# A two-layer graph network on one core: the adjacency of layer 0 turned two groups ahead, six one-hot tiles on GpSimd, the last attention turned through two PSUM banks

## The chip, the cores and the metric

One core of one Trainium2 chip runs the program. The metric is the device time of one execution in microseconds (us). TensorE (PE, with its weight loads shown as PEld), VectorE (DVE), ScalarE (ACT) and GpSimd (POOL) each run their own instruction list; SyncE (SP) issues DMAs. The engines wait for one another through semaphores.

## What is computed

The inputs are `x` (4096 rows of 512) and `adj` (4096 x 4096 zeros and ones, about four ones in a thousand beside the diagonal). Cut to what matters, the reference does:

```
h  = max(layernorm(x), 0)
mx = h @ W[head];  t = mx . a_dst          # 8 heads of 64
x  = x + softmax over adj of (s_i + t_j) applied to mx           # layer 0
h  = max(layernorm(x), 0)
q, k, v = h @ Wqs, h @ Wks, h @ Wvs                              # 8 heads of 64
x  = x + sum over heads of softmax(q k^T / 8, masked by adj, own column + 0.01) v Wo   # layer 1
```

In layer 0 the term `s_i` falls out of the softmax, so a row's sum needs only the ones of `adj` and `exp(t_j)`: it is `adj @ (exp(t) * mx)` divided by `adj @ exp(t)`.

## The kernel before, in words

The work is cut into NT = 32 tiles of 128 rows and runs in four blocks one after the other, each closed by a barrier of all engines.

**Values of layer 0** (`gat_values`, to about 151 us) computes `exp(t) * mx` for all rows, in a high and a low float16 part (`emx`).

**Sums of layer 0** (`gat_attention`, lines 548 to 790, about 151 to 680 us). For each of the 32 row tiles, a 128 x 4096 strip of `adj` is loaded (`rows`, line 685, issued by ACT), cast to zeros and ones in bfloat16 by DVE (`cast_rows`, line 717) and turned by PE, one 128 x 128 block at a time, with a matmul against the identity and ten more columns (`turn`, line 645). The 32 blocks of a strip go in NG = 6 groups, five of six blocks and one of two, through two PSUM buffers (`psT[:, g % 2]`). ACT copies each turned group to SBUF (`colsT`, `evacuate`, line 682). DVE reads the ten extra columns from the same PSUM buffer (`read_words`, line 726: packed adjacency bits and flags for layer 1) and raises `words_read`, which frees the buffer. PE then multiplies each turned block with `emx`, four matmuls of 260 columns for each block (line 669), into `psO`. When a strip is summed, DVE divides, adds `x`, and takes the statistics of the next layer norm (`finish`, line 738).

The order is written out by hand and the same on all engines: a loop over tiles `t`, and in it over groups `g`. At step (t, g) PE turns group g of tile t + 1 and then sums group g of tile t. So the whole of tile 0 (32 blocks) is turned in a prologue, before the first sum. DVE, at the same step, reads the words of group g of tile t + 1 and casts group g of tile t + 2; `finish(t)` comes behind the last group. The last two tiles are written out on their own.

At the end of the block the weights of layer 1 are made ready. SP (`load_ahead`, line 617) waits until all strips are cast, since the weights take the space of `rows`, then loads four tiles of layer-0 output and twelve pieces of the weights Wks, Wqs, Wvs. ACT (line 702) waits until all blocks are turned, since one of the halves takes the space of the cast strips, and writes the high float16 half of each of the three weights; DVE (`split_ahead`, line 769) writes the low halves. In DVE's list this stands ahead of `finish` of the last tile.

**Projection** (`project`, lines 1260 to 1719, about 680 to 1026 us) computes q, k and v in 96 outputs (o = 0 to 95, four PSUM banks in turn: PE may begin output o once DVE has made the low part of o - 4). Woven in is the list of keys for each row tile T: a one-hot tile of 33 x 128 x 128 (`hot`) is compared into being, and PE multiplies it with the key codes (`find`, line 1442). Tiles with T % 4 == 3 are compared by GpSimd, 33 instructions each (line 1419); the other 24 by DVE, one instruction each (line 1669, `spot`). A one-hot tile T is due behind output 26 + 35 T // 16, `find(T)` four outputs later, `name(T)` (DVE, lines 1680 and 1681) five later; what is due behind output 95 comes at the end. SP stores the finished rows (line 1396) and waits for all stores at the end of the block.

**Gathered attention** (`gathered_attention`, lines 1722 to 2180, from 1026 us) goes through 32 query tiles of 17 units each. The attention of tile T - 1 is turned by PE within tile T, in two parts of 256 columns (`turn_att`, line 1887), both through bank 1 of `psK`; ACT takes the high half of a part (`att_high`, line 1985), DVE the low half (`att_low`, line 2091), and the second part's turn waits for the first part's low half. Then PE multiplies with Wo (`project` of that block, line 1920). For the last tile these steps stand alone behind the loop, and nothing else uses bank 0 of `psK` then.

Of the kernel before, what the change touches and what calls it, by code (L numbers as in the profile page):

```python
# [547 lines left out]
def gat_attention(nc, sh, x, adj, emx, mv1, x1D, bits, seen, least, wk, wq, wv, pre, c):  # L548
# [8 lines left out]
    TG = 2 * IN_BANK  # L557
    NG = -(-NT // TG)
    GT = 4
    assert NG % 2 == 0  # L560
    with ExitStack() as ctx:
        s = Scope(nc, ctx, "ga")
# [44 lines left out]
        def by_bank(a, g, n):  # L607

            return a.rearrange("p (b m) c -> p b m c", m=min(IN_BANK, n))

        @block.sync
        def _(sp):
            for k in range(2):
                sp.dma_start(xt[:, k, :], x[k * P:(k + 1) * P, :]).then_inc(x_in[k], 16)
                sp.sem_inc(x1_out[k], 16)

            def load_ahead():
                sp.wait_ge(cast, NG * NT)
                for k in range(2):
                    sp.wait_ge(x1_out[k], 48)  # L620
                sp.dma_start(pre.h0, x1D[0:GT * P, :].rearrange("(t p) d -> p t d", p=P)).then_inc(h_in, 16)
                for n, m in ((1, wk), (0, wq), (2, wv)):
                    for j in range(sh.DC):
                        sp.dma_start(pre.w[:, n, j, :].rearrange("p (h d) -> p h d", h=H),
                                     m[:, j * P:(j + 1) * P, :].rearrange("h p d -> p h d")).then_inc(w_in[n], 16)

            def step(i, last):
                if last:
                    load_ahead()
                for k in range(2):  # L630
                    t = 2 * i + k
                    sp.wait_ge(x1_ready, t + 3)
                    sp.dma_start(x1D[ds(t * P, P), :], x1[:, k, :]).then_inc(x1_out[k], 16)
                    if not last:
                        sp.dma_start(xt[:, k, :], x[ds((t + 2) * P, P), :]).then_inc(x_in[k], 16)

            in_pairs(sp, NT // 2, step)
            for k in range(2):
                sp.wait_ge(x1_out[k], 16 * (NT // 2) + 16)

        @block.tensor
        def _(pe):
            pe.sem_inc(summed, 2)

            def turn(t, k, g):
                pe.wait_ge(cast, NG * t + g + 1)
                pe.wait_ge(words_read, NG * t + g + 1)
                pe.sem_inc(waited, 1)
                a, b = group(g)
                for j in range(a, b):  # L650
                    m = j - a
                    last = nc.tensor.matmul(psT[:, g % 2, m // IN_BANK, m % IN_BANK * TC:(m % IN_BANK + 1) * TC], rows01[:, k, j * P:(j + 1) * P], c.turner[:],  # L652
                                            start=m % IN_BANK == 0, stop=m % IN_BANK == IN_BANK - 1 or j == b - 1, skip_group_check=True)
                last.then_inc(turned, 1)

            def step(i, last):
                for k in range(2):
                    t = 2 * i + k
                    for g in range(NG):
                        if not (last and k == 1):  # L660
                            turn(t + 1, 1 - k, g)
                        pe.wait_ge(cols_ready, NG * t + g + 1 + 2)
                        if g == 0:
                            pe.wait_ge(x1_ready, t + 1)
                        pe.sem_inc(waited, 1)
                        for j in range(*group(g)):
                            for b in range(2):
                                for q in range(2):
                                    mm = nc.tensor.matmul(psO[:, k, b, 0:sh.GC], colsT[:, k, j * P:(j + 1) * P],  # L669
                                                          emx[:, j, q, b * sh.GC:(b + 1) * sh.GC],  # L670
                                                          start=j == 0 and q == 0, stop=j == NT - 1 and q == 1)
                    mm.then_inc(summed, 1)

            for g in range(NG):
                turn(0, 0, g)
            in_pairs(pe, NT // 2, step)

        @block.scalar
        def _(act):
            act.sem_inc(cols_ready, 2)  # L680

            def evacuate(t, k, last):
                if not last:
                    act.wait_ge(cast, NG * t + NG)
                    act.dma_start(rows[:, k, :], adj[ds((t + 2) * P, P), :]).then_inc(rows_in[k], 16)
                for g in range(NG):
                    if g == 0:
                        act.wait_ge(summed, t + 1)
                    act.wait_ge(turned, NG * t + g + 1)
                    act.sem_inc(waited, 1)  # L690
                    a, b = group(g)
                    nc.scalar.activation(by_bank(colsT[:, k, a * P:b * P].rearrange("p (j c) -> p j c", c=P), g, b - a), turned_tiles(g, 0, P), ACT.Copy).then_inc(cols_ready, 1)  # L692

            def step(i, last):
                for k in range(2):
                    evacuate(2 * i + k, k, last)

            in_pairs(act, NT // 2, step)
            act.wait_ge(eps_set, 1)
            act.wait_ge(stats_done, GT + 2)  # L700
            nc.scalar.activation(pre.rstd[:, 0:GT], mv1[:, 0:GT, 1], ACT.Sqrt, bias=eps[:]).then_inc(std_done, 1)
            act.wait_ge(turned, NG * NT)
            for n in (1, 0, 2):
                act.wait_ge(w_in[n], 16 * sh.DC)
                nc.scalar.activation(pre.w16[n][:, 0], pre.w[:, n], ACT.Copy, scale=W_SCALE).then_inc(w_hi, 1)
            act.wait_ge(norm_ready, 1)
            act.wait_ge(h_in, 16)
            for g in range(GT):
                nc.scalar.activation(pre.h0[:, g, :], pre.h0[:, g, :], ACT.Relu, bias=pre.shift[:, g:g + 1], scale=pre.rstd[:, g:g + 1])

        @block.vector
        def _(dve):
# [1 line left out]
            dve.sem_inc(x1_ready, 2)  # L714
            dve.sem_inc(stats_done, 2)

            def cast_rows(t, k, g, first=False):
                if not first:
                    if g == 0:
                        dve.wait_ge(rows_in[k], (t - k) * 8)  # L720
                    dve.wait_ge(turned, NG * (t - 2) + g + 1)
                    dve.sem_inc(waited, 1)
                cols = slice(group(g)[0] * P, group(g)[1] * P)
                nc.vector.tensor_scalar(rows01[:, k, cols], rows[:, k, cols], 0.0, None, ALU.is_gt).then_inc(cast, 1)

# [31 lines left out]
            def step(i, last):  # L757
                for k in range(2):
                    t = 2 * i + k
                    for g in range(NG):  # L760
                        if not (last and k == 1):
                            read_words(t + 1, g)
                        if not last:
                            cast_rows(t + 2, k, g)
                    if last and k == 1:
                        split_ahead()
                    finish(t, k)
# [10 lines left out]

            nc.vector.memset(eps[:], EPS).then_inc(eps_set, 1)
            dve.sem_inc(cast, NG)  # L780
            for g in range(NG):
                read_words(0, g)
                cast_rows(1, 1, g, True)
            in_pairs(dve, NT // 2, step)

            dve.wait_ge(stats_done, NT + 2)
# [473 lines left out]
def project(nc, sh, x1D, wo, wo16, mv1, qD, rowD, bits, seen, key_at, own_at, fits, pre, c):  # L1260
# [12 lines left out]
    with ExitStack() as ctx:  # L1273
# [61 lines left out]
        LAST = NGR * OUTS - 1  # L1335
        TURN_AT = (7, 8, 9, 10)
        CENTRE_AT = 2
        WO_HIGH, WO_LOW = 3 * OUTS + 4, 4 * OUTS + 4
        COUNT_AT = 14
        COUNTED = 16  # L1340
# [13 lines left out]

        def on_pool(T):

            return T % 4 == 3

        def dve_turn(T):

            return 3 * (T // 4) + T % 4

        def hot_of(T):

# [357 lines left out]
def gathered_attention(nc, sh, qD, rowD, key_at, own_at, fits, wo16, x1D, out, scale, least, flags, c):  # L1722
# [26 lines left out]
    with ExitStack() as ctx:  # L1749
# [72 lines left out]
        def key_bank(j):  # L1822

            return turn_place(j) % 2 if j >= TURN_AHEAD else j % 2

        def score_bank(u):

            return (u + (u > 13)) % 2
# [43 lines left out]
        def _(pe):  # L1872
# [12 lines left out]
                tr.then_inc(turned, 1)  # L1885

            def turn_att(T, part):
                if part == 0:
                    pe.wait_ge(att_ready, T)
                    pe.wait_ge(keys_ready, T * SL if isinstance(T, int) and T == NT else T * SL + 10)  # L1890
                else:
                    pe.wait_ge(att_lo, 2 * T + 1)
                to = psK[:, 1, 0:2 * AC].bitcast(F32)
                pe.sem_inc(waited, 1)
                for m in range(AC // P):
                    tr = nc.tensor.transpose(to[:, m * P:(m + 1) * P], att[:, part * AC + m * P:part * AC + (m + 1) * P], c.ident[:])  # L1896
# [68 lines left out]
        def _(act):  # L1965
# [19 lines left out]
            def att_high(T, part):  # L1985
                act.wait_ge(att_turned, 2 * T + part - 1)
                act.sem_inc(waited, 1)
                nc.scalar.activation(attT[:, 0, part * AC:(part + 1) * AC], psK[:, 1, 0:2 * AC].bitcast(F32), ACT.Copy).then_inc(att_hi, 1)

            def step(T, first, last):  # L1990
                for u in range(NU):
# [24 lines left out]
        def _(dve):  # L2016
# [74 lines left out]
            def att_low(T, part):  # L2091
                dve.wait_ge(att_hi, 2 * T + part - 1)  # L2092
                dve.sem_inc(waited, 1)
                cols = slice(part * AC, (part + 1) * AC)
                nc.vector.tensor_tensor(attT[:, 1, cols], psK[:, 1, 0:2 * AC].bitcast(F32), attT[:, 0, cols], ALU.subtract).then_inc(att_lo, 1)  # L2095

            def finish(T):
                dve.wait_ge(projected, T + 1)
# [678 lines left out]
```

## Time and profile before

| what | value |
|---|---|
| device time, median of 3 runs | 2041.98 us (2041.7 to 2043.12) |
| the profiled execution's own time | 2038.59 us |
| its span, first to last instruction | 2036.3 us |
| busy: PE, DVE, ACT, POOL | 94%, 69%, 55%, 35% of the span |
| mean granted TensorE clock | 0.974 of full speed |

The profiled execution is one run; 2.29 us of its time lie outside the span. A busy share is a mean over four blocks with different limits. Rows of a timeline give the start in us from the span's first instruction, the duration, the engine, the line of the kernel, the operation, output and inputs, and in brackets how long the engine stood idle before and what ended it. Instructions of a kind that follow one another are merged into one row with their count (x12). A row of the windows gives a stretch, its length, then the busy us and the instructions that began in it for PE, PEld, DVE, ACT and POOL, then the granted TensorE clock (1.00 is 2.4 GHz, 0.50 is 1.2 GHz), the DMA share and GB/s.

### The profile page before, as it was taken

To read this page: it belongs to the slowest core of one execution; us is meant where nothing else is said; L and a number is where in the kernel's file an instruction comes from. 1 tells how busy PE (TensorE), PEld (TensorE's weight loads), DVE (VectorE), ACT (ScalarE), POOL (GpSimd) and SP (SyncE) were. 2 spreads that over 40 slices of the span, in tenths; PEclk is the share of its full clock that TensorE was granted. 3 is DMA by queue.
4 is the path that set the end of the run, shared out by engine and by line. 5 is a ranking of instruction groups with operands and counts; after the bars stand their busy time and mean duration, and the time that the engine had idled before them with its cause. 6 is when DMAs were issued, how large, how long until landed. Compare 5 with 4: busy or idle time off the path is not lost. (4 is left out here: it accounts for less than half of the span.)

```text
span 2036.3 us, 79662 instructions
## 1 busy us (share of the span) xinstructions
PE 1906.7 (94%) x30479; PEld 1523.0 (75%) x30479; DVE 1402.9 (69%) x3305; ACT 1115.9 (55%) x1631; POOL 721.6 (35%) x748
## 2 busy tenths in 40 slices
PE   6979999999999898988959999999999999999995
PEld 3548888888888544544548888888888888888884
DVE  7564445544444668878537888888888888888884
ACT  4653222222223332322147788778778778878873
POOL 1000000000000009999954444444444444444440
PEclk9998999999999899989969999999999999999998
DMA  5115444444444633322288899999999999989991
GB/s 191 45 41 193 155 154 157 169 173 169 155 154 130 160 131 102 100 84 74 84 288 289 302 320 307 302 320 322 299 310 323 306 307 322 311 298 321 319 294 42
DMA packets 166189, 434.19 MB, mean 213 GB/s; under 512 B 63075, under 2 KB 67172, under 8 KB 162022
## 3 DMA queue, kind: packets, MB, share of 16 engines
q0 software_dynamic: 64512, 266.10, 37.9%
q1 hardware_dynamic: 93126, 103.19, 16.0%
q10 hardware_dynamic: 8480, 63.97, 8.8%
q8 instruction: 43, 0.70, 0.2%
q14 instruction: 28, 0.23, 0.0%
HBM read 389.02 MB, written 44.18 MB: 213 GB/s over the span
## 5 line engine op out<-in xcount | busy, mean ns | idle before, releaser
L1836 POOL DMA_INDIRECT gt_kv<-key_value_rows,all_key_at x448 | 448.4, 1001 | 511.9 <-PE gt_psO L1937 503.2
L669 PE MATMUL ga_psO<-l_emx,ga_colsT 128*128 128x260 f16 x4096 | 485.0, 274 | 0.0
L1969 ACT ACTIVATE gt_kT<-gt_psK 128x1024 f16<-128x1024 f16 x448 | 458.7, 1024 | 19.6 <-PE gt_psK L1884 18.8
L669 PEld LDWEIGHTS ga_psO<-l_emx,ga_colsT 128*128 128x128 bf16 x4096 | 390.1, 97 | 54.0
L1976 ACT ACTIVATE gt_e<-gt_psS 128x512 f32<-128x512 f32 x544 | 325.3, 598 | 183.9 <-PE gt_psS L1917 155.1
L1917 PEld LDWEIGHTS gt_psS<-gt_q,gt_kT 128*128 128x128 f16 x8704 | 329.2, 98 | 68.6 <-issue 1.1
L2070 DVE TENSOR_TENSOR gt_weight<-gt_e,gt_weight 128x512 f16<-128x512 f32 x544 | 373.7, 687 | 3.8
L1917 PE MATMUL gt_psS<-gt_q,gt_kT 128*128 128x64 f16 x8704 | 344.1, 193 | 0.0
L692 ACT ACTIVATE ga_colsT<-ga_psT 128x768 bf16<-128x768 f32 x192 | 141.6, 739 | 369.5 <-PE ga_psT L652 320.5
L1936 PE MATMUL gt_psO<-gt_kv,gt_weight 128*128 128x65 f16 x4352 | 335.8, 193 | 6.2 <-issue 4.5
L1937 PE MATMUL gt_psO<-gt_kv,gt_weight 128*128 128x64 f16 x4352 | 336.4, 193 | 0.0
L2065 DVE CAST gt_weight<-gt_e 128x512 f16<-128x512 f32 x544 | 233.9, 430 | 147.9 <-ACT gt_e L1976 106.4
L1936 PEld LDWEIGHTS gt_psO<-gt_kv,gt_weight 128*128 128x128 f16 x4352 | 297.2, 98 | 3.3 <-issue 3.3
L1419 POOL TENSOR_SCALAR pj_hot<-all_slot_of,pj_slot 128x128 f16<-128x128 f16 x264 | 263.1, 1015 | 78.7 <-DVE pj_slot L1648 78.7
L1937 PEld LDWEIGHTS gt_psO<-gt_kv,gt_weight 128*128 128x128 f16 x4352 | 283.0, 97 | 4.2 <-issue 3.5
L1884 PE MATMUL gt_psK<-all_ident,gt_kv 128*128 128x128 f16 x3584 | 276.2, 220 | 10.4 <-DMA gt_kv<-key_value_rows,all_key_at 9.8
L1411 POOL MEMSET pj_no_row<- 1x2320 f16 x1 | 2.0, 2021 | 644.2 <-POOLq L105 644.2
L1884 PEld LDWEIGHTS gt_psK<-all_ident,gt_kv 128*128 128x128 f16 x3584 | 209.3, 98 | 11.4 <-issue 11.4
L1914 PE MATMUL gt_psS<-gt_mask,all_mask_ident 128*128 128x512 f16 x544 | 206.5, 380 | 10.4 <-issue 10.1
L731 DVE CAST adj_bits<-ga_psT 128x48 f32 (+1 forms) x192 | 38.5, 201 | 240.8 <-ACT ga_colsT L692 230.2
L152 PE MATMUL pj_psP<-pre_big,pj_hT 128*128 128x512 f16 x768 | 180.0, 385 | 0.0
L152 PEld LDWEIGHTS pj_psP<-pre_big,pj_hT 128*128 128x128 f16 x768 | 75.3, 99 | 86.3 <-issue 6.1
(194 smaller groups left out, 1996.8 us busy)
## 6 DMA issues: line engine op xcount, KB each, us to landing
pre_big<-in_adj ACTq DMA_DIRECT2D x30, 2048.0 KB
key_value_rows<-pj_row SPq DMA_DIRECT2D x32, 516.0 KB, 2.8
gt_q<-query_tiles SPq DMA_DIRECT2D x128, 128.0 KB
ga_xt<-in_x SPq DMA_DIRECT2D x32, 256.0 KB
x<-ga_x SPq DMA_DIRECT2D x32, 256.0 KB
pre_big<-x SPq DMA_DIRECT2D x8, 1024.0 KB, 5.5
query_tiles<-pj_query SPq DMA_DIRECT2D x64, 128.0 KB, 2.5
gt_xt<-x SPq DMA_DIRECT2D x32, 256.0 KB
```

The lines of the kernel that those rows point to most:

```text
L152: mm = nc.tensor.matmul(out, a[:, p], b[:, q], start=not begun and j == 0 and k == 0, stop=j == n - 1 and k == 2)
L669: mm = nc.tensor.matmul(psO[:, k, b, 0:sh.GC], colsT[:, k, j * P:(j + 1) * P], emx[:, j, q, b * sh.GC:(b + 1) * sh.GC], start=j == 0 and q ...
L1419: eq = nc.gpsimd.tensor_scalar(hot_of(T)[:, j, :], c.slot_of[:], slot[:, T, j:j + 1], None, ALU.is_equal)
L1836: nc.gpsimd.indirect_dma_start(out=kv[:, j, :], out_offset=None, in_=rowD, in_offset=bass.IndirectOffsetOnAxis(ap=key_at[:, T, j:j + 1], a ...
L1884: tr = nc.tensor.transpose(psK[:, key_bank(j), h * P:(h + 1) * P], kv[:, j, h * P:(h + 1) * P], c.ident16[:])
L1917: mm = nc.tensor.matmul(psS[:, bank, h, :], kT[:, j % KEYS, h * P:(h + 1) * P], q[:, half, h, part, :], start=False, stop=part == 1, skip_ ...
L1936: nc.tensor.matmul(to, of, kv[:, j, v0 + dh:v0 + dh + OC], start=u == FIRST[half] and h % HB == 0, stop=False, skip_group_check=True)
L1937: mm = nc.tensor.matmul(to[:, 0:dh], of, kv[:, j, v0:v0 + dh], start=False, stop=u == LAST[half], skip_group_check=True)
L1969: nc.scalar.activation(kT[:, j % KEYS, :], psK[:, key_bank(j), :], ACT.Copy).then_inc(keys_ready, 1)
L1976: nc.scalar.activation(e[:, u % RING], psS[:, score_bank(u)], ACT.Exp, scale=scale / W_SCALE).then_inc(exp_done, 1)
L2065: nc.vector.tensor_copy(weight[:, u % WEIGHTS, :, 0, :], e[:, u % RING]).then_inc(hi_done, 1)
L2070: nc.vector.tensor_tensor(weight[:, u % WEIGHTS, :, 1, :], e[:, u % RING], weight[:, u % WEIGHTS, :, 0, :], ALU.subtract).then_inc(lo_done, 1)
```

## The change

Three edits. In layer 0 a constant LEAD = 2 says how many groups the turn runs ahead of the sum; `ahead(t, k, g)` names the group that is LEAD groups behind (t, g) in the order of work. At step (t, g) PE turns that group, DVE reads its words and casts the same group of the tile after it. The prologue turns two groups. In the projection GpSimd keeps its one-hot tiles only below T = 24. In the gathered attention the second part of the last tile is turned into bank 0 and does not wait for the first part's low half.

```
@@ gat_attention
+    LEAD = 2
+        def ahead(t, k, g):
+            return (t, k, g + LEAD) if g + LEAD < NG else (t + 1, 1 - k, g + LEAD - NG)
         def _(pe):
             pe.sem_inc(summed, 2)
+            pe.sem_inc(turned, 2 * NG)
                     for g in range(NG):
-                        if not (last and k == 1):
-                            turn(t + 1, 1 - k, g)
+                        if not (last and k == 1 and g + LEAD >= NG):
+                            turn(*ahead(t, k, g))
-            for g in range(NG):
+            for g in range(LEAD):
                 turn(0, 0, g)
# ACT
-                    act.wait_ge(turned, NG * t + g + 1)
+                    act.wait_ge(turned, NG * t + g + 1 + 2 * NG)
-            act.wait_ge(turned, NG * NT)
+            act.wait_ge(turned, NG * NT + 2 * NG)
# DVE
-            def cast_rows(t, k, g, first=False):
-                if not first:
-                    if g == 0:
-                        dve.wait_ge(rows_in[k], (t - k) * 8)
-                    dve.wait_ge(turned, NG * (t - 2) + g + 1)
-                    dve.sem_inc(waited, 1)
+            def cast_rows(t, k, g):
+                if g == 0:
+                    dve.wait_ge(rows_in[k], (t - k) * 8 + 16)
+                dve.wait_ge(turned, NG * t + g + 1)
+                dve.sem_inc(waited, 1)
                     for g in range(NG):
-                        if not (last and k == 1):
-                            read_words(t + 1, g)
-                        if not last:
-                            cast_rows(t + 2, k, g)
+                        end = last and k == 1
+                        if not (end and g + LEAD >= NG):
+                            at, kt, gt = ahead(t, k, g)
+                            read_words(at, gt)
+                            if not (end or last and g + LEAD >= NG):
+                                cast_rows(at + 1, 1 - kt, gt)
-            for g in range(NG):
+            for k in range(2):
+                dve.sem_inc(rows_in[k], 16)
+            for g in range(LEAD):
                 read_words(0, g)
-                cast_rows(1, 1, g, True)
+                cast_rows(1, 1, g)
@@ project
+        POOL_TILES = 24
         def on_pool(T):
-            return T % 4 == 3
+            return T % 4 == 3 and T < POOL_TILES
         def dve_turn(T):
-            return 3 * (T // 4) + T % 4
+            return sum(1 for U in range(T) if not on_pool(U))
@@ gathered_attention
+        def att_bank(T, part):
+            return 0 if isinstance(T, int) and T == NT and part == 1 else 1
             def turn_att(T, part):
+                end = isinstance(T, int) and T == NT
-                else:
+                elif not end:
                     pe.wait_ge(att_lo, 2 * T + 1)
-                to = psK[:, 1, 0:2 * AC].bitcast(F32)
+                to = psK[:, att_bank(T, part), 0:2 * AC].bitcast(F32)
```

`att_high` and `att_low` read from the same `att_bank`.

## Rows read from the trace of the kernel before

**Rows 1.** Busy time by engine in a stretch of layer 0's sums (windows)

```profile
300.00:450.00 150.00, 150.00 (x1492) 132.95 (x1490) 74.08 (x278) 41.10 (x56) 0.00 (x0) 1.00 0.43 157
```

**Rows 2.** Timeline, PE at the start of layer 0's sums

```profile
153.70 1.58 PE L652 MATMUL ga_psT<-all_turner,pre_big 128*128 128x138 bf16 x12 [0.84 <-issue]
...
158.75 0.85 PE L652 MATMUL ga_psT<-all_turner,pre_big 128*128 128x138 bf16 x6 [1.56 <-DVE adj_seen L733]
...
159.39 4.81 PE L669 MATMUL ga_psO<-l_emx,ga_colsT 128*128 128x260 f16 x24
```

**Rows 3.** The same stretch by busy time and granted clock (windows, columns as in rows 1)

```profile
163.00:164.00 1.00, 1.00 (x9) 0.78 (x8) 0.00 (x0) 0.00 (x0) 0.00 (x0) 0.78 0.96 410
```

**Rows 4.** Timeline, one tile in the steady part of layer 0's sums

```profile
617.94 0.45 PEld L652 LDWEIGHTS ga_psT<-all_turner,pre_big 128*128 128x128 bf16 x6
...
620.22 0.56 DVE L724 TENSOR_SCALAR pre_big<-pre_big 128x768 bf16<-128x768 f32 x1
...
627.00 0.21 PEld L652 LDWEIGHTS ga_psT<-all_turner,pre_big 128*128 128x128 bf16 x2
...
628.00 0.45 PEld L652 LDWEIGHTS ga_psT<-all_turner,pre_big 128*128 128x128 bf16 x6
...
628.83 0.21 DVE L743 RECIPROCAL ga_rsum<-ga_psO 128x8 f32 x1
...
632.11 0.21 DVE L731 CAST adj_bits<-ga_psT 128x48 f32 x1 [0.16 <-issue]
```

**Rows 5.** Timeline, the last two tiles of layer 0's sums

```profile
647.86 0.41 SPq L621 DMA_DIRECT2D pre_big<-x  x1
...
659.21 0.21 PEld L652 LDWEIGHTS ga_psT<-all_turner,pre_big 128*128 128x128 bf16 x2
...
659.44 15.24 PE L669 MATMUL ga_psO<-l_emx,ga_colsT 128*128 128x260 f16 x136
...
663.65 4.52 DVE L777 SCALAR_TENSOR_TENSOR pre_big<-pre_big 128x2048 f16<-128x2048 f32 x2
...
668.57 1.91 ACT L705 ACTIVATE pre_big<-pre_big 128x2048 f16<-128x2048 f32 x1 [2.72 <-DMA pre_big<-in_L_gnn_Wvs]
...
674.71 0.21 DVE L743 RECIPROCAL ga_rsum<-ga_psO 128x8 f32<-128x8 f32 x1 [1.91 <-PE ga_psO L669]
```

**Rows 6.** Waits in the projection and just behind it (us in total, times, longest)

```profile
PE pj_psI L1454 <- POOL pj_hot L1419: 23.5, 5, 7.9
```

**Rows 7.** DVE's one-hot tiles by their line (ns min/median/max, first and last start)

```profile
L1669 DVE TENSOR_TENSOR pj_hot<-all_slot_of,pj_slot x24: 4539/4568/4746, 767.9 to 1006.4; 128x4224 f16<-128x4224 f16 x24
```

**Rows 8.** Timeline, the end of the projection

```profile
1011.62 7.34 SPq L1396 DMA_DIRECT2D key_value_rows<-pj_row  x4
1011.84 0.69 DVE L1700 SCALAR_TENSOR_TENSOR pj_row<-pj_psP,pj_row 128x512 f16<-128x512 f32 x1
...
1017.92 0.69 DVE L1700 SCALAR_TENSOR_TENSOR pj_row<-pj_psP,pj_row 128x512 f16<-128x512 f32 x1 [1.75 <-ACT pj_row L1541]
...
1023.63 0.20 PE L1454 MATMUL pj_psI<-pre_big,pj_hot 128*128 128x14 f16 x1 [5.48 <-POOL pj_hot L1419]
...
1024.86 0.15 DVE L1681 COPY all_own_at<-pj_psI 128x5 f32<-128x5 f32 x1
...
1026.02 2.47 SPq L1844 DMA_DIRECT2D gt_q<-query_tiles  x4
```

**Rows 9.** SP's own waits at the end of the projection (in total, times, longest)

```profile
SPq L1406 <- DMA key_value_rows<-pj_row: 2.2, 1, 2.2
```

**Rows 10.** Timeline, the last attention turned

```profile
2015.13 0.66 PE L1896 MATMUL gt_psK<-all_ident,gt_att 128*128 128x128 f32 x2 [2.89 <-DVE gt_att L2089]
2015.91 0.38 ACT L1988 ACTIVATE gt_attT<-gt_psK 128x256 f16<-128x256 f32 x1 [2.95 <-PE gt_psK L1896]
2016.44 0.42 DVE L2095 TENSOR_TENSOR gt_attT<-gt_psK,gt_attT 128x256 f16<-128x256 f32 x1 [1.46 <-ACT gt_attT L1988]
...
2018.32 0.42 DVE L2095 TENSOR_TENSOR gt_attT<-gt_psK,gt_attT 128x256 f16<-128x256 f32 x1 [1.46 <-ACT gt_attT L1988]
```

More of the change, by code:

```diff
@@ L1887, in turn_att @@
             def turn_att(T, part):
+                end = isinstance(T, int) and T == NT
                 if part == 0:
                     pe.wait_ge(att_ready, T)
-                    pe.wait_ge(keys_ready, T * SL if isinstance(T, int) and T == NT else T * SL + 10)
-                else:
+                    pe.wait_ge(keys_ready, T * SL if end else T * SL + 10)
+                elif not end:
                     pe.wait_ge(att_lo, 2 * T + 1)
-                to = psK[:, 1, 0:2 * AC].bitcast(F32)
+                to = psK[:, att_bank(T, part), 0:2 * AC].bitcast(F32)
                 pe.sem_inc(waited, 1)
@@ L1987, in att_high @@
                 act.sem_inc(waited, 1)
-                nc.scalar.activation(attT[:, 0, part * AC:(part + 1) * AC], psK[:, 1, 0:2 * AC].bitcast(F32), ACT.Copy).then_inc(att_hi, 1)
+                nc.scalar.activation(attT[:, 0, part * AC:(part + 1) * AC], psK[:, att_bank(T, part), 0:2 * AC].bitcast(F32), ACT.Copy).then_inc(att_hi, 1)
             def step(T, first, last):
@@ L2094, in att_low @@
                 cols = slice(part * AC, (part + 1) * AC)
-                nc.vector.tensor_tensor(attT[:, 1, cols], psK[:, 1, 0:2 * AC].bitcast(F32), attT[:, 0, cols], ALU.subtract).then_inc(att_lo, 1)
+                nc.vector.tensor_tensor(attT[:, 1, cols], psK[:, att_bank(T, part), 0:2 * AC].bitcast(F32), attT[:, 0, cols], ALU.subtract).then_inc(att_lo, 1)
             def finish(T):
```

## The prediction, made before the changed kernel was run

> **What bounds the kernel now.** I read the windows first, to see which engine has no gap in each stretch, then the timeline at the seams between the blocks, then the waits.
>
> In the steady part of layer 0 PE is busy for all 150.00 us of a 150 us stretch, DVE and ACT for 74.08 and 41.10 [rows 1]. Nothing is to be had there but PE work, and the change removes none: it moves 20 turned blocks from ahead of a sum to behind it. So layer 0 can change only at its two ends, or by a new wait inside.
>
> At its start, PE turns tile 0 group by group and waits for the two PSUM buffers between; it then runs unbroken from the group turned at 158.75, and its first 24 sum matmuls take 4.81 us [rows 2], at half clock: the granted clock rises within the slice 163 to 164, whose mean is 0.78 [rows 3]. At the end, PE has no turns left behind 659.4 and sums 136 times in 15.24 us; DVE meanwhile makes the low halves of the weights, is done early, idles 1.91 us and begins the last `finish` at 674.71 [rows 5]. PE's end sets this block's end, and the weights are hidden by under 2 us.
>
> In the projection PE waits for one-hot tiles of GpSimd five times, 23.5 us in all [rows 6]; the last of these, 5.48 us, stands at the very end, for tile 31 [rows 8]. The last attention is a chain of PE, ACT and DVE with each alone [rows 10].
>
> **Layer 0, the start.** The prologue's first 12 blocks stay. The next group, today at 153.70 [rows 2], is already the first step of the new loop, with 24 sums behind it. A buffer comes free with `words_read`, behind ACT's copy, so the wait for `cols_ready` ahead of a sum is met by the time the turn is let through. PE's unbroken run thus starts at 153.7 in place of 158.75, 5.05 us sooner, but with 12 blocks turned where today 32 are. Those 20 come later at full clock, at 0.45 / 6 = 0.07 us each [rows 4]: 20 x 0.07 = 1.4 and 5.05 - 1.4 = 3.65, so PE's end comes 3.7 us sooner, provided that the clock rises as long after the run begins as it does now. No row shows that delay for the new start. If it rose at once, the 24 sums would lose 2.4 us (half of 4.81) and the end come 6.1 sooner; if 24 more sums ran at half clock, 1.3 sooner. I take 3.7, as in the nearest row.
>
> The Trainium skill (TensorE: Matmul & The Clock Gate, Part 1) says that the point at which the rate rises moves from run to run of one kernel, since the hardware watches activity on a clock of its own. By that rule 3.7 is a middle value, and the sum below would be as likely 1 us lower as 1 us higher.
>
> **Layer 0, the middle.** Turn, copy, words and cast keep their distances: the cast is still one tile ahead of its turn, so ACT's load of the next strip, which waits for all six casts, sits where it sat relative to both. What changes neighbours is `finish`: it now stands behind the second group's words and a cast of 768 columns, not behind the short group. Count from the turn at step (t, 5). The cast ends at 2.84 (620.22 + 0.56 - 617.94); `finish` until the next words takes 3.28 (628.83 to 632.11), the words some 0.5: 6.6. PE has a step of six turns and eight sums, four turns more than the 1.00 of 627.00 to 628.00, then two steps of 3.02 (a third of 617.94 to 627.00): it asks for that buffer at 1.3 + 6.0 = 7.3 [rows 4]. It waits for nothing, with 0.7 us to spare. The added waits in `cast_rows` are for turns a tile old: nothing.
>
> **Layer 0, the end.** Here the lead of four groups was worth something. The last turn today starts at 659.21 and 15.24 us of sums follow [rows 5]; then only 56 sums follow (56 / 136 x 15.24 = 6.28). With PE ending at 674.68 - 3.7 = 671.0, it starts at 664.5, 5.3 us later than today. ACT may touch the weights only behind it (its list has the last copy, a table load, a square root and three weight copies there), DVE behind ACT. Today DVE's first low half starts 4.44 us behind that turn [rows 5], so now at 668.9; three at 2.26 (4.52 / 2) end at 675.7, and `finish` of the last tile stands behind them in DVE's list. So it begins at 675.7 in place of 674.71: 1.0 us LATER, though PE is done 3.7 us sooner. The loads move too: SP waits for the last cast, one tile (16.1) ahead of that turn and 1.83 behind that tile's own short turn (627.00 to 628.83) [rows 4]: 664.5 - 16.1 + 1.8 = 650.2, against 647.86 [rows 5]. Thirteen DMA issues and, behind them in SP's queue, the store of tile 30 move by 2.4. The last weight then lands at 668.57 + 2.4 = 671.0, its copy ends at 672.9, and DVE wants it at 668.9 + 4.5 = 673.4: covered, by 0.5. Layer 0: +1.0, between -1.4 and +3.4 by the clock.
>
> **One-hot tiles.** GpSimd drops tiles 27 and 31; the four waits for tiles 11 to 23 stay, since its first six keep their pace. DVE takes two of 4.57 us [rows 7]. Tile 27 falls behind output 85, where DVE idles for ACT; the outputs behind it have four banks of slack, and the query stores that wait for its low parts have until 1011.62, when SP turns to the last rows [rows 8]. Tile 31 falls behind output 93's low part: from 1011.84 + 0.69 = 1012.5 to 1017.1, in front of output 94's; that one then fills the 1.75 us of idle time ahead of 1017.92 [rows 8]. The last low part stays at 1017.92. PE takes tile 31 right behind tile 30, at 1023.63 - 5.48 = 1018.15, and DVE has read it 1.4 later (1024.86 + 0.15 - 1023.63), at 1019.5 in place of 1025.0 [rows 8]. Then SP is late next: its last row store is issued by 1018.96 (1011.62 + 7.34) [rows 8] and waited for 2.2 us [rows 9], to 1021.2; the store ahead of it now goes out close to it and shares the engines: I add 0.3, between 0 and 1.8, the mean spacing of the four (7.34 / 4): 1021.5. Today the next block's first DMA comes 1.0 us behind DVE's last copy (1024.86 + 0.15 to 1026.02) [rows 8]; so it comes at 1022.6: -3.4. Ends: -5.2, if stores set nothing, and 0, if DVE's new work came wholly late.
>
> **The last attention.** Today the second part begins behind the first's low half, and DVE starts its two low halves 1.88 us apart (2016.44, 2018.32) [rows 10]. With a bank of its own the second pair of turns follows at once; ACT is free of the first copy at 2016.29 (2015.91 + 0.38) and DVE of the first low half at 2016.86, where it can take the second: 2018.32 - 2016.87 = 1.45 sooner. All behind is a chain: -1.45.
>
> **The sum.** +1.0 - 3.4 - 1.45 = -3.85 on the profiled execution's 2038.59 (span 2036.3 and 2.29 around it): 2034.7. That execution lies 3.39 below the median of the runs, 2041.98; against the median I say 2038.1.
>
> **The rivals.**
> (a) *The start is kept.* If the weights are ready in time after all, layer 0 gives -3.7 and the sum is -8.55: 2033.4. For it: DVE idled today. Against: it idled 1.91 and its chain moves by 5.3. 8%.
> (b) *The clock rises early in layer 0*, on the new dense start. The Trainium skill's rule, named above, allows it. Half-way to the early end, layer 0 is -0.2 and the sum -5.05: 2036.9. 8%.
> (c) *GpSimd's wait turns into another.* If tile 27 or 31 holds up DVE's low parts so that PE or the last stores wait, its term is -1 and the sum -1.45: 2040.5. For it: a 4.57 us instruction in an in-order list. Against: the holes above. 13%.
> (d) *Slower: a new wait in every tile.* `finish` ahead of the words of group 2 (DVE, line 738) has 0.7 us to spare; each 0.1 beyond that costs PE 31 x 0.1 = 3.1 us. It undoes the gain from 0.83 on and makes it slower by over 0.2% from 0.96 on; 1.0 gives 31 x 0.3 = 9.3, 2047.4. Against: rows 4 leave the 0.7. 6%.
>
> **How the numbers follow.** 0.2% is 4.1 us, about what a measurement can tell here. The forecast, 65%, lies just inside it: 27 parts of it beyond -4.1, 38 within. Faster: 27 + 8 + 8 = 43%. Same: 38 + 13 = 51%. Slower: 6%. The range leaves out (a), (d) and the far clock: 2035.0 to 2041.0.
>
> **What would show it.** In the changed trace: the first sums near 154.5; no PE idle for `words_read` in the middle; the last 136 sums no longer in one piece, PE ending 3.7 sooner, then about 10 us of PE idle, and DVE's last `finish` with no idle before it. Four waits for GpSimd's tiles, none at the end; SP's store wait last in the projection. Low halves of the last attention back to back. I am wrong if DVE still idles ahead of the last `finish`, if PE waits in each tile, or if the projection ends with DVE.

## The result, and the profile after

The changed kernel takes 2036.54 us (median of 9 runs, 2034.89 to 2039.95), the kernel before 2041.98 (9 runs, 2039.21 to 2044.38). The ratio is 0.9974, with a 95% interval of 0.9964 to 0.9984: 5.4 us less, between 3.3 and 7.4. The forecast was 3.85 less and 2038.1, with a range of 2035.0 to 2041.0. The profiled execution of the changed kernel is 2034.89, with a span of 2033.1.

**Layer 0, the start.** Timeline of the changed kernel; PE's first turns lie 0.94 us later than before (152.26 against 151.32), since the block ahead of them ended later.

```profile
152.26 1.54 PE L658 MATMUL ga_psT<-all_turner,pre_big 128*128 128x138 bf16 x12 [8.80 <-DVEq L787]
154.64 0.85 PE L658 MATMUL ga_psT<-all_turner,pre_big 128*128 128x138 bf16 x6 [0.84 <-issue]
155.28 4.60 PE L675 MATMUL ga_psO<-l_emx,ga_colsT 128*128 128x260 f16 x24
```

The first sums begin 3.0 us behind the first turn, where before they began at 159.39 [rows 2], 8.1 behind it. The windows (stretch, length, busy us of PE, PEld, DVE, ACT and POOL, granted clock, DMA share, GB/s) show where the granted clock goes to its upper level:

```profile
158.00:159.00 1.00, 1.00 (x7) 0.69 (x6) 0.16 (x1) 0.00 (x0) 0.00 (x0) 0.55 1.15 494
159.00:160.00 1.00, 1.00 (x13) 0.90 (x12) 0.00 (x0) 0.00 (x0) 0.00 (x0) 1.00 0.10 41
```

It rises near 158.9, 3.6 us behind the first sum; before, it rose in 163 to 164 [rows 3], 4.1 behind it.

**Layer 0, the end.** Timeline of the changed kernel, PE, DVE and ACT:

```profile
664.99 0.21 PEld L658 LDWEIGHTS ga_psT<-all_turner,pre_big 128*128 128x128 bf16 x2
...
665.22 6.37 PE L675 MATMUL ga_psO<-l_emx,ga_colsT 128*128 128x260 f16 x56
...
669.34 6.69 DVE L784 SCALAR_TENSOR_TENSOR pre_big<-pre_big 128x2048 f16<-128x2048 f32 x3 [1.43 <-ACT pre_big L711]
671.36 1.91 ACT L711 ACTIVATE pre_big<-pre_big 128x2048 f16<-128x2048 f32 x1 [0.25 <-DMA pre_big<-in_L_gnn_Wvs]
...
675.95 0.20 DVE L748 RECIPROCAL ga_rsum<-ga_psO 128x8 f32<-128x8 f32 x1
...
681.13 1.94 PE L1443 MATMUL pj_psT<-all_ident,pre_big 128*128 128x128 f32 x8 [9.54 <-PEq L105]
```

56 sums stand behind the last turn, no longer 136 [rows 5]. They end at 671.59; less the 0.94, that is 4.0 us sooner than 674.68. But DVE's three low halves now run in one piece up to 676.03 and the last `finish` follows with nothing in brackets: it did not wait for PE, PE had been done for 4.4 us. PE then stands idle for 9.54 us up to the projection's first turn. From layer 0's first turn to the projection's first turn it is 528.87 us, against 528.58 before (151.32 to 679.90): the sooner start is used up.

**The projection.** Waits of PE in the changed kernel (us in total, times, longest):

```profile
PE pj_psI L1464 <- POOL pj_hot L1429: 18.9, 4, 8.2
```

Four waits in place of five [rows 6], and none for tile 31. Timeline of the end (the 4.55 us row of DVE is tile 31; PE's row at 1021.43 begins tile 30's lookup):

```profile
1015.85 7.42 SPq L1406 DMA_DIRECT2D key_value_rows<-pj_row  x4
...
1016.76 4.55 DVE L1679 TENSOR_TENSOR pj_hot<-all_slot_of,pj_slot 128x4224 f16<-128x4224 f16 x1
...
1021.43 0.17 PE L1466 MATMUL pj_psI<-pj_own,pj_hot 128*128 128x5 f16 x1
...
1023.49 0.15 DVE L1691 COPY all_own_at<-pj_psI 128x5 f32<-128x5 f32 x1
...
1027.10 0.72 DVE L2044 TENSOR_SCALAR gt_own<-all_slot_one,all_own_at 128x64 f16<-128x64 f16 x4 [3.46 <-PEq L105]
1027.14 2.47 SPq L1858 DMA_DIRECT2D gt_q<-query_tiles  x4
```

and SP's own waits from 1000 to 1030:

```profile
SPq L1416 <- DMA key_value_rows<-pj_row: 2.5, 2, 1.3
```

DVE's last copy is done at 1023.64, yet the next block's first DMA comes 3.5 us behind it, no longer 1.0 [rows 8]: SP's last row stores, issued up to 1023.27 and waited for, close the block. From tile 30's lookup to that first DMA it is 5.71 us. In the kernel before it was 8.90, from this row to the 1026.02 of [rows 8]:

```profile
1017.12 0.17 PE L1456 MATMUL pj_psI<-pj_own,pj_hot 128*128 128x5 f16 x1
```

**The last attention.** Timeline of the changed kernel:

```profile
2014.18 1.09 PE L1911 MATMUL gt_psK<-all_ident,gt_att 128*128 128x128 f32 x4 [2.89 <-DVE gt_att L2104]
2014.96 0.81 ACT L2003 ACTIVATE gt_attT<-gt_psK 128x256 f16<-128x256 f32 x2 [2.96 <-PE gt_psK L1911]
2015.49 0.85 DVE L2110 TENSOR_TENSOR gt_attT<-gt_psK,gt_attT 128x256 f16<-128x256 f32 x2 [1.46 <-ACT gt_attT L2003]
...
2016.49 4.06 PE L152 MATMUL gt_psS<-all_wo,gt_attT 128*128 128x512 f16 x12 [1.22 <-DVE gt_attT L2110]
```

The two halves of each step follow at once and merge into rows of x4 and x2; before, each stood by itself with 1.46 of idle time between [rows 10]. From the first turn to Wo's first product it is 2.31 us in place of 3.76.

### The profile page after: what moved, and what is told of

It reads as the page before. It is cut to its first block and busy times, and to the rows that moved or that the text cites. A ratio compares the mean times of both kernels' runs of the same rounds, so it can differ in the third digit from the quotient of the medians.

```text
span 2033.1 us, 79577 instructions
## 1 busy us (share of the span) xinstructions
PE 1904.3 (94%) x30479; PEld 1521.4 (75%) x30479; DVE 1409.9 (69%) x3307; ACT 1116.3 (55%) x1631; POOL 667.5 (33%) x682
## 5 line engine op out<-in xcount | busy, mean ns | idle before, releaser
L1429 POOL TENSOR_SCALAR pj_hot<-all_slot_of,pj_slot 128x128 f16<-128x128 f16 x198 | 209.5, 1079 | 79.2 <-DVE pj_slot L1658 79.2
```

## The experiments

In the table "layer 0" is the time from its first turn to the projection's first turn, "end" that from tile 30's lookup to the next block's first DMA, both from the profiled execution. Each ratio is against runs of the kernel before on the same chip.

| kernel | ratio, 95% interval | layer 0 | waits for GpSimd | end |
|---|---|---|---|---|
| before | 1 | 528.58 | 23.5 | 8.90 |
| the change | 0.9974 (0.9964 to 0.9984) | 528.87 | 18.9 | 5.71 |
| lead_only | 1.0008 (0.9998 to 1.0017) | 528.66 | 23.4 | 7.86 |
| tiles_only | 0.9988 (0.9979 to 0.9997) | 529.18 | 18.0 | 5.71 |
| banks_only | 0.9995 (0.9986 to 1.0004) | 528.82 | 24.7 | 9.51 |
| all_three | 0.9975 (0.9966 to 0.9984) | 528.09 | 18.8 | 5.71 |
| lead4 | 0.9969 (0.9958 to 0.9981) | 527.33 | 16.0 | 5.73 |
| weights_early | 0.9955 (0.9941 to 0.9968) | 524.43 | 18.8 | 5.71 |
| tile27 | 0.9979 (0.9970 to 0.9989) | 528.85 | 18.8 | 5.72 |
| tiles_spaced | 0.9877 (0.9862 to 0.9892) | 528.87 | none | 5.71 |
| both | 0.9849 (0.9836 to 0.9863) | 524.63 | none | 5.72 |
| both_lead4 | one run, 2012.19 us | 526.40 | none | 5.72 |
| both_dve | 0.9863 (0.9847 to 0.9880) | 524.51 | none | 6.21 |

### One part at a time

`lead_only`, `tiles_only` and `banks_only` are the kernel before with the first, the second or the third edit of the diff alone; `all_three` is the change again, beside them.

> The kernel before with the lead of two groups in layer 0 and nothing else. Theory (the weights' chain eats the start): from layer 0's first turn to the projection's first turn 528 to 530 us, against 528.6 in the kernel before, though PE's last sum ends 3 to 4.5 us sooner counted from the first turn; PE then idle about 9.5 us, DVE's last low half ends at the last finish with no idle time between. Device time within 1.5 us of the kernel before. Rival (the start is kept): the stretch is 525 us or less and the time 3.5 us shorter.

> The kernel before with six one-hot tiles on GpSimd and nothing else. Theory (the last wait goes, the stores set the new end): from the find of tile 30 to the next block's first DMA 5.5 to 6 us, against 8.9; SP's wait for the row stores is the last thing in the projection; four waits of PE for GpSimd, 17 to 20 us, as before without the last. Device time 2.5 to 3.5 us shorter. Rival (DVE's two new tiles are paid elsewhere): DVE holds up the outputs behind 85 and 93, the find of tile 30 comes later against tile 26 by over 1 us (27.8 in the kernel before), and the time is within 1.5 us.

> The kernel before with the second part of the last attention in a bank of its own and nothing else. Theory: from that attention's first turn to the first product with Wo 2.31 us against 3.76, so 1.45 shorter; all behind it as before, but for the clock, which may rise within those twelve matmuls or not (4.1 to 5.1 us for them). Device time 1 to 2.5 us shorter. Rival (hidden by the final stores or flags): the time from the last y to the end grows by what was won.

> The changed kernel again, on the chip of the three single edits. If the edits are independent, its time is the sum of the three: about 4 to 6 us shorter than the kernel before, and the three stretches read as in the single edits (528 to 530, 5.5 to 6, 2.31). If they interact, its gain is less than the sum by over 1.5 us.

The edit of layer 0 alone gains nothing: +1.6 us of 2040 (-0.4 to +3.5). Its trace shows the same end as the whole change, no idle time of DVE ahead of the last `finish`, and 9.5 us of PE idle behind its sums:

```profile
664.46 6.37 PE L675 MATMUL ga_psO<-l_emx,ga_colsT 128*128 128x260 f16 x56
...
668.58 6.70 DVE L784 SCALAR_TENSOR_TENSOR pre_big<-pre_big 128x2048 f16<-128x2048 f32 x3 [1.42 <-ACT pre_big L711]
...
675.19 0.20 DVE L748 RECIPROCAL ga_rsum<-ga_psO 128x8 f32<-128x8 f32 x1
```

The tiles alone gain 2.4 (0.6 to 4.3), just under the 2.5 to 3.5 expected, with the end at 5.71, as in the change. Their rival does not come: tile 30's lookup stays 27.8 us behind tile 26's, so DVE's two new tiles hold up no output. The banks alone give -1.0 (-2.9 to +0.8): the step itself went from 3.76 to 2.30 us, but the median cannot tell that from nothing. The three singles add up to -1.8 and `all_three` gives -5.1 (-6.9 to -3.3). Each single is uncertain by some 1.9 us, their sum by 3.3 and the difference of 3.3 us between the two by some 3.8. So this shows no part that works only with another, and does not exclude one.

### Tile 27 or tile 31

```
-        POOL_TILES = 24
+        POOL_TILES = 28
```

> All three parts, but GpSimd makes seven one-hot tiles (3, 7, to 27) in place of six: of the two that were moved to VectorE, tile 27 goes back and only tile 31 stays moved. Theory (the end of the projection is shorter because tile 31, the last of all, no longer comes late from GpSimd; tile 27 never held anything): from tile 30's lookup to the next block's first transfer 5.7 us, as with six tiles, TensorE waits four times for GpSimd, 18 to 20 us, none of them at tile 27, and the time is within 2 us of the change. Rival (it is VectorE's or GpSimd's load that counts, whichever tile it is): the end takes 7 us or more, or a fifth wait stands at tile 27, and half of the 3.2 us is lost.

The theory held: four waits, 18.8 us, none at tile 27, the end at 5.72, and 0.9979, within the intervals of the change. Of the two tiles that were moved, only 31 held anything.

### What takes back the start

`lead4`: LEAD = 4 in place of 2.

> All three parts, with the turns of layer 0 four groups ahead in place of two. Theory (the work behind the last turn, the weights' turns, ScalarE's three high halves and VectorE's three low halves, ends layer 0, and not TensorE's sums): 24 more rows' turns stand ahead of the first sums, so the start gains about 2 us less at the end of TensorE's sums than with two groups; but the last turn now lies some 100 sums, about 12 us, ahead of the end, so the chain behind it is done when the sums end. The last division then has no wait for the low halves, and the stretch from layer 0's first turn to the projection's first turn is 526 to 527 us, against 528.1 to 528.9 with two groups; the time is 1 to 2.5 us shorter than that of the change. Rival (the chain behind the last turn costs nothing, what ended layer 0 is TensorE): the later start is all that is felt, the stretch is 530 to 531 us, and the time 1 to 2 us longer than that of the change.

`LEAD = 4` turns 24 blocks ahead of the first sum in place of 12, and PE's sums end 2.0 us later than with two groups (521.28 behind the first turn, against 519.33). The direction was the theory's, the size was not: 527.33, outside its 526 to 527. The row says why:

```profile
669.06 1.91 ACT L711 ACTIVATE pre_big<-pre_big 128x2048 f16<-128x2048 f32 x1 [2.52 <-DMA pre_big<-in_L_gnn_Wvs]
...
671.01 2.29 DVE L784 SCALAR_TENSOR_TENSOR pre_big<-pre_big 128x2048 f16<-128x2048 f32 x1 [1.73 <-ACT pre_big L711]
673.21 0.20 DVE L748 RECIPROCAL ga_rsum<-ga_psO 128x8 f32<-128x8 f32 x1
```

With the turn out of the way Wv itself comes late: ACT waits 2.52 us for its load, and the last low half and `finish` stand behind that, 0.9 us behind PE's last sum. The expectation had left the transfers out. By the time of the runs `lead4` cannot be told from the change.

`weights_early` takes the chain apart (the diff's core; all loads, copies and low halves are the same in number):

```
 # SP
+                    sp.wait_ge(cast, NG * NT if n == 2 else NG * (NT - 1))
 # ACT
+                    if last and k == 1:
+                        if g == 2:
+                            high_weights(1)
...
+                        if g == 4:
+                            act.wait_ge(turned, NG * (NT - 1) + 2 * NG)
+                            high_weights(0)
+                        if g == 5:
+                            high_weights(2)
 # DVE
+                        if end and g == 1:
+                            low_weights(0, 1)
```

> All three parts, and the chain behind layer 0's last turn taken apart: Wk and Wq are loaded behind tile 30's casts in place of tile 31's, the load of h0 goes last, ScalarE makes the high halves between its copies of tile 31, and VectorE makes one low half between tile 31's words and two behind them. Theory (this chain takes back the 4 us that the start gains): the low halves are done when TensorE's sums end, the last division starts at the end of the sums with TensorE as its releaser, the stretch of layer 0 is 524 to 525.5 us against 528.1 to 528.9, and the time is 3 to 4.5 us shorter than that of the change. Rival (the chain is not what ends layer 0, or the moved halves delay ScalarE's copies of tile 31 and TensorE's last turns by as much): the stretch stays within 1 us of 528.5 and so does the time.

Layer 0 falls to 524.43 us, 4.4 under the change, and the kernel by 9.2 us (6.5 to 12.0), some 4 more than the change; the intervals of the two times just touch, so that the 4 us rest on the trace. The timeline shows what ends the block now:

```profile
664.55 6.37 PE L675 MATMUL ga_psO<-l_emx,ga_colsT 128*128 128x260 f16 x56
...
665.88 4.49 DVE L798 SCALAR_TENSOR_TENSOR pre_big<-pre_big 128x2048 f16<-128x2048 f32 x2
...
670.96 0.21 DVE L757 RECIPROCAL ga_rsum<-ga_psO 128x8 f32<-128x8 f32 x1 [0.60 <-PE ga_psO L675]
...
676.15 1.08 PE L1457 MATMUL pj_psT<-all_ident,pre_big 128*128 128x128 f32 x4 [5.22 <-PEq L105]
```

DVE waits 0.60 us for PE ahead of `finish`, and PE's idle time behind it is 5.22, no longer 9.54. So the 4 us of the start were there all the time; the weights' chain had taken them.

### GpSimd's tiles

`tiles_spaced`: six tiles on GpSimd as in the change, but every fifth.

```
-            return T % 4 == 3 and T < POOL_TILES
+            return T % 5 == 4
...
+        def pool_turn(T):
+            return sum(1 for U in range(T) if on_pool(U))
```

Buffers and waits for GpSimd's tiles are counted by `pool_turn` in place of `T // 4`.

> All three parts, with GpSimd's six tiles in the projection put at every fifth tile (4, 9, 14, 19, 24, 29) in place of every fourth (3, 7, to 23). Theory (the four waits of TensorE for GpSimd's tiles, 18.9 us in all, stand there because GpSimd needs about as long for a tile as four tiles last, and each behind the other falls later): with five tiles' time GpSimd is never late, the waits fall from 18.9 us to under 3 us, the clock does not fall behind them either, the projection's stretch goes from 346 us to 322 to 331 us and the time to 2014 to 2023 us. Rival 1 (VectorE sets the pace in the projection): the waits for GpSimd go but TensorE waits as long for VectorE's tiles or slots, the time stays within 3 us of the change. Rival 2 (GpSimd is slowed by VectorE's instructions and not by its own queue of tiles): the waits stay at over 12 us, and the tile that ends last, 29, holds the end of the projection, which gives back the 3 us of the one-hot part.

The waits are gone from PE's list, not only under 3 us, and the kernel takes 2016.02 us, some 20 us less than the change. In the traces the projection up to tile 30's lookup goes from 340.3 to 318.2 us, 22 for 18.9 us of waits: the granted clock no longer falls behind them either. In the change one such fall lies behind tile 23's wait (windows, columns as above):

```profile
965.00:979.00 14.00, 7.16 (x53) 3.60 (x54) 4.85 (x3) 0.91 (x2) 6.78 (x5) 0.63 0.10 39
```

The reason that GpSimd was late stands in the view of its line, in the change (ns min/median/max, first and last start):

```profile
L1429 POOL TENSOR_SCALAR pj_hot<-all_slot_of,pj_slot x198: 596/602/5178, 762.2 to 971.2; 128x128 f16<-128x128 f16 x198
```

Half of its instructions take 0.60 us, the longest 5.18: 4.58 longer, the time of one tile of DVE [rows 7]. The trace shows which ones are long. Of DVE's 26 one-hot tiles 20 run while GpSimd is at work, and GpSimd has just 20 instructions above 4 us (4.66 to 5.18): one lies beside each of these 20 tiles and ends 0.4 to 0.7 us behind it. Two stretches of equal length in the change, the first that of one tile of DVE, the second without one (windows; the last count in brackets is of the instructions that GpSimd began):

```profile
879.04:883.59 4.55, 4.55 (x25) 2.34 (x24) 4.55 (x3) 1.09 (x2) 4.55 (x2) 1.00 0.28 116
884.40:888.95 4.55, 4.55 (x50) 2.46 (x48) 3.96 (x10) 1.72 (x4) 4.55 (x8) 1.00 0.59 234
```

At 0.60 a tile is 33 x 0.60 = 19.9 us; six took 209.5, 34.9 each, which leaves 15.0. The 20 long instructions are 4.3 us longer than the others, 14.4 us a tile, nearly all of it. PE came back for GpSimd's next tile every 28 to 30 us (four lookups in `tiles_spaced`, where nothing waits). Every fifth gives it some 36; it then took 225.0 / 6 = 37.5 (24 long instructions, four a tile). That is a little more than 36, but it begins ahead of the first lookup: tile 4 is done 17.3 us before PE asks for it, tile 29 only 6.0. Six tiles fit so; the margin shrinks with each. No run changed DVE's instructions by themselves, so that they are the cause is read from this match. The Trainium skill (SBUF — State Buffer, SBUF: two separate sides) says that a VectorE instruction with two SBUF inputs and a GpSimd instruction that reads SBUF need one shared pair of ports, that the one that starts first holds it for the whole instruction, and that the other is blocked meanwhile; by that rule GpSimd's longest instruction is one of DVE's and its own, and the trace agrees, 5.18 against 4.57 + 0.60. The other way round the trace shows little of it: DVE's 20 tiles begin within an instruction of GpSimd and take 4.54 to 4.73 us, against 4.55 where GpSimd is silent.

`both` is the sum of this and `weights_early`; `both_lead4` is it with LEAD = 4, and `both_dve` it with no tile on GpSimd (`on_pool` is never true).

> The two edits before this one together: the chain behind layer 0's last turn taken apart, and GpSimd's six tiles at every fifth tile. Theory: the stages do not touch one another, so the gains add: layer 0's stretch 524 to 525.5 us, waits for GpSimd under 3 us, time 2010 to 2019 us, under both kernels. Rival (a gain in one stage only moves the clock's fall in the next): the time is no more than 2 us under the better of the two single edits.

> The kernel with the weights' chain taken apart and GpSimd's tiles at every fifth, with layer 0's turns four groups ahead in place of two. Theory (a longer lead costs at the start what its turns take, and its only return was cover for the chain behind the last turn, which is covered here already): the sums end about 2 us later, the last division starts at their end, and layer 0's stretch is 526.3 to 526.8 us against 524.4 and 524.6 with two groups. Rival (a lead of two groups costs small waits along the way that four would save): the stretch is 525 us or less.

> The kernel with the weights' chain taken apart, with VectorE making all 32 one-hot tiles and GpSimd none. Theory (VectorE has just room for them: in the middle of the projection it is busy for 40.2 us of 46, and one tile more in five is 5.8 us more, 46.0 of 46): VectorE becomes the bound or stands on its edge, TensorE waits 2 to 20 us for VectorE's tiles and slots, and the time is 2010 to 2030 us, not under that of the kernel with six tiles on GpSimd by more than 2 us. Rival (GpSimd's instructions slow VectorE's, so that without them VectorE's 4.57 us for a tile shorten): a tile takes under 4.2 us, no wait for VectorE comes up, and the time is 2008 to 2012 us, the same as with six tiles on GpSimd.

`both` takes 2010.14 us, 30.8 us under the kernel before (28.0 to 33.5), and 5.9 us under the better of the two edits it joins, so its rival falls and the gains add; the intervals of `both_dve` and `tiles_spaced` still touch its own. Its profiled execution, 2016.24 us, is the slowest of its five. In it layer 0 is 524.63, and no wait for GpSimd is left. `both_lead4` gives 526.40 for layer 0: with the chain covered, the longer lead only costs, 1.8 us, as expected. In `both_dve` PE waits for DVE's tiles once, 5.2 us at the first lookup, as in `both` (6.0), and 8.7 us for DVE's `pj_hT`, 5.4 in `both`: the theory's waits come, but small, and not at the tiles. VectorE is on its edge:

```profile
877.00:923.00 46.00, 41.90 (x381) 22.77 (x379) 44.94 (x51) 15.38 (x25) 0.00 (x0) 1.00 0.38 121
```

44.94 of 46 us (it was 40.23 in `both`, in the same stretch). A tile took 4.55 us with GpSimd silent and 4.58 on average in this stretch of `both` with it at work, so the rival fell too: DVE is not what is slowed. What six spaced tiles on GpSimd are worth (0.9849 against 0.9863, some 3 us) is less than the two intervals can tell.

## Why the prediction came out as it did

**The start, -3.7.** PE's last sum came 4.0 us sooner, counted from the first turn. The mechanism was right: 12 blocks turned, then an unbroken run, the other 20 turns behind it. The clock's delay came from the nearest row, 4.1 us behind the first sum, and was 3.6; the first 24 sums took 4.60 us in place of 4.81, which is about half of the 0.4 that the step missed. In all eight profiles with `LEAD = 2` the clock rose 2.0 to 3.8 us behind the first sum, in the three with the old order (`before`, `tiles_only`, `banks_only`) 4.1 to 5.3, so the nearest row was somewhat late. The page named there (the Trainium skill, TensorE: Matmul & The Clock Gate, Part 1) lets that point move from run to run; the trace agrees: in `all_three`, the same program as the change, it rose 2.0 us behind the first sum and PE's last sum came 4.8 us sooner than before.

**The middle, nothing.** No PE idle stands between two tiles; 300 to 450 is 150.00 us of PE busy, as in [rows 1]. `finish` with 0.7 us to spare was enough, and the slower rival (d) did not come.

**The end, +1.0.** The mechanism was right and is shown by `weights_early`: the low halves, not PE, set the last `finish`, with no idle time ahead of it. The size was not, and this term of the sum is the one that was mis-sized: the last `finish` came 0.3 later (523.69 behind the first turn, 523.39 before), not 1.0. The last turn came 0.45 sooner than reckoned, mostly the 0.4 by which the start did better; the low halves began 4.35 behind it (4.44 forecast) and took 6.69 (6.78). Over the profiles of one order the point itself moves by as much: 522.9 to 523.7 in the five with this order and the chain in place, 523.4 to 524.0 in the three with the old order. So what is shown is that the sooner start is used up, and not that the block ends later. Rival (a), the start kept, is not what the change does, but what a further edit makes of it.

**One-hot tiles, -3.4.** The end is 3.2 shorter, with SP's stores last, as forecast, and DVE done 3.5 us ahead of the next block's first DMA. Rival (c) did not come: PE waits for no tile of DVE there, and SP's last store is issued 1.84 us behind tile 30's lookup, as before. `tile27` shows that tile 31 is all of it. What the step left out: the four waits that "stay" were the larger matter, 18.9 us with the clock's falls behind them, and the term was worked out as if nothing could be had there. That is no error of the sum for this change, but the profile named it [rows 6].

**The last attention, -1.45.** Measured 3.76 to 2.31: -1.45.

**The sum.** The terms as measured are +0.3 - 3.2 - 1.45 = -4.35, for -3.85. The two profiled executions differ by 3.70. The rest lies where no step spoke: +0.9 in the block ahead of layer 0, +3.1 in the projection (from its first turn to tile 30's lookup, 340.3 us against 337.2), -2.9 behind the projection beside the 1.45, and -0.5 outside the span. That the +3.1 and the -2.9 nearly cancel is luck.

In the projection the granted clock behind tile 23's wait stays at its lower level for 10.2 us where it did for 6.8 (half-microsecond windows, from 967.9 and from 965.6), and at the projection's start until 10.3 us behind the first turn where it was 9.2. `lead_only`, `tile27` and `all_three` have 340.1, 340.2 and 339.5 up to tile 30's lookup, `tiles_only` and `banks_only` 337.8 and 337.6. `weights_early`, with the same lead, has 337.6 too, but that does not speak against the lead: it has the same 10.2 us behind tile 23, and is shorter because the clock rises 4.2 us behind the projection's first turn. All five profiles with `LEAD = 2` and that wait have the 10.2, the three with the old order and `lead4` 6.8. How layer 0's order would do this some 300 us later no run shows, so whether it does, or chance, is not settled: it would be some 2.5 us, in `lead_only` as in the change, and the interval of `lead_only` allows it.

Of the 2.9 behind the projection 1.05 lie in Wo's last twelve products, 4.06 for 5.11, in which the clock rose; in `banks_only`, where it rose only at their end, they take 5.20. In `all_three`, the same program, they take 4.90, and all that lies behind the projection gains 0.4 beyond the 1.45, not 2.9. So most of it is that one execution's and not the change's.

So the median lies 1.55 us under the forecast, which its interval allows too (3.85 is between 3.3 and 7.4), with one term 0.7 too dear. Rival (b), an earlier clock in layer 0, named 2036.9, which is nearer to the 2036.54 than the forecast is. The clock did rise earlier, but layer 0 as a whole shows +0.3 in the change and -0.5 in `all_three`, where (b) says -0.2 and the forecast +1.0: by these runs (b) is not excluded.

## What to carry to other kernels

When a start is brought forward, look at what the old order hid at the other end: here the longer lead was the cover for a chain of loads, copies and halves, and only when that chain was taken apart did the 4 us show. Where a queue of waits has one producer, compare its time for a unit, with what stops it, to the time between two calls: 34.9 against 28 to 30 us said that every fourth tile cannot hold; every fifth, 37.5 against some 36, held for six tiles because the producer starts ahead, and gave 20 us where moving the last tile gave 2.4. A step of 1.45 us that is exact in the trace can still be invisible in a median.

## What was not expected

GpSimd's 0.60 us compare took up to 5.18 us beside DVE's 4.55 us compare, while DVE lost nothing measurable (4.55 alone, 4.58 beside it). And here the waits of TensorE cost more than themselves: without 18.9 us of them the projection up to tile 30's lookup is 22 us shorter, and the clock's falls behind them are gone too.
